# Adding a constant with TensorE in three stages, later scaling, and a new split of the dense work

### What does this kernel compute?

```python
edge_index = jnp.stack([src, dst])
h = jnp.maximum(_layernorm(x, axis=-1), 0.0)
x = x + _L0_gnn_ref(h, edge_index, ...)   # attention over edges, bias, elu
h = jnp.maximum(_layernorm(x, axis=-1), 0.0)
x = x + _L1_gnn_ref(h, edge_index, edge_attr_64, ...)
h = jnp.maximum(_layernorm(x, axis=-1), 0.0)
x = x + _L2_gnn_ref(h, edge_index, edge_type_8, ...)   # relations, layernorm * gamma + beta
h = jnp.maximum(_layernorm(x, axis=-1), 0.0)
x = x + _L3_gnn_ref(h, edge_index, ...)   # attention with self loops, layernorm, relu, + x
```

### What does the change do?

In the stages c0, c1 and a2, TensorE now makes x plus the constant in PSUM bank 4: a matmul with three bf16 parts of the constant (their sum is the fp32 row), then a matmul of x with the identity. VectorE's statistics and ScalarE's relu read the bank; the relu writes the SBUF tile that they read before. In the "a" stages VectorE scales Q and writes the output at the end of a chunk's dense work, behind the statistics of the gathered rows. The two tables split the halves over the stages anew. The set-up makes and stores the three parts.

```diff
--- before.py
+++ after.py
@@ -105,6 +105,7 @@
     be2b = sb("be2b", [P, F], F32)
     be3b = sb("be3b", [P, F], F32)
     cb2 = sb("cb2", [P, F], F32)
+    c0p = sb("c0p", [3, F], BF16)
     heads = sb("heads", [P, 1], F32)
     epsc = sb("epsc", [P, 2], F32)
     STS = [sb(f"STS{i}", [P, NT * 6], F32) for i in range(2)]
...
@@ -305,6 +309,12 @@
             link(dve.tensor_scalar(tB, c0b[:, :], 0.0, -1.0, ALU.max, ALU.add))
             dve.wait_ge(ac, 1)
             link(dve.tensor_tensor(c0b[:, :], tA, tB, ALU.add))
+            link(dve.tensor_copy(c0r, c0b[0:1, :]))
+            for part in range(3):
+                link(dve.tensor_copy(c0parts[part], c0r))
+                if part < 2:
+                    link(dve.tensor_copy(c0back, c0parts[part]))
+                    link(dve.tensor_tensor(c0r, c0r, c0back, ALU.subtract))
             link(dve.tensor_tensor(cb2[:, :], c0b[:, :], be2b[:, :], ALU.add))
 
             dve.wait_ge(pl, 2)
@@ -415,11 +425,13 @@
 
 
     STAGES = ("a0", "c0", "a1", "c1", "a2", "r", "a3")
-    FIRST_STEPS = dict(zip(STAGES, (41, 49, 41, 41, 18, 9, 0)))
-    SECOND_STEPS = dict(zip(STAGES, (0, 44, 10, 49, 44, 44, 9)))
-    BY_POOL = {"a0": (), "c0": ("c0", "xb", "g2", "xh"), "a1": ("xb", "xh"), "c1": ("xb", "g2", "xh"),
+    FIRST_STEPS = dict(zip(STAGES, (41, 49, 24, 49, 32, 4, 0)))
+    SECOND_STEPS = dict(zip(STAGES, (0, 40, 28, 40, 40, 43, 9)))
+    BY_POOL = {"a0": (), "c0": ("xb", "g2", "xh"), "a1": ("xb", "xh"), "c1": ("xb", "g2", "xh"),
                "a2": ("xb", "xh"), "r": ("xb", "xh"), "a3": ()}
     assert sum(FIRST_STEPS.values()) == NDC + 3 and sum(SECOND_STEPS.values()) == NDC + 4
+
+    BY_PE = ("c0", "c1", "a2")
 
     def steps(ph, c):
 
@@ -479,6 +491,22 @@
                     sp.dma_start(X3[d % 4][:, :, :],
                                  T3[EP + d * CH:EP + (d + 1) * CH, :].rearrange("(p g) f -> p g f", g=G)).then_inc(e_ld[d % 4], 16)
 
+    def x1(ph, d):
+
+        return BK[4][:, :].rearrange("p (g f) -> p g f", g=G) if ph in BY_PE else UU[d % 4][:, :, :]
+
+    def dense_pe_x1(te, ph, c):
+        for t1, t2 in steps(ph, c):
+            ok0, d0 = at(t1, 0)
+            if ok0 and ph in BY_PE:
+                s = d0 % 4
+                te.wait_ge(d_ld[s], (d0 // 4) * 16 + 16)
+                at_least(te, d_bnx, d0)
+                at_least(te, d_u, d0)
+                te.matmul(BK[4][:, :], ones3[:, :], c0p[:, :].unsqueeze(1).broadcast_to([3, G, F]), start=True, stop=False)
+                te.matmul(BK[4][:, :], ident[:, :], X[s][:, :, :].rearrange("p g f -> p (g f)"),
+                          start=False, stop=True).then_inc(d_x1, 1)
+
     def first_bias(eng, d):
 
         s = d % 4
@@ -516,7 +544,33 @@
                 dve.scalar_tensor_tensor(SM["nm3"][:, n1 % 4, :], MV["3"][:, n1 % 4, :, 0], -1.0, SM["r3"][:, n1 % 4, :],
                                          ALU.mult, ALU.mult).then_inc(e_nm3, 1)
 
-    def dense_dve_first(dve, ph, c):
+    def scaled_q(dve, n3):
+
+        dve.wait_ge(e_r5, n3 + 1)
+        for g in range(G):
+            last = dve.scalar_tensor_tensor(QF[:, g, :], QF[:, g, :], SM["r5"][:, n3 % 4, g:g + 1],
+                                            be3b[:, :], ALU.mult, ALU.add)
+            if g % 2:
+                last.then_inc(e_o, 1)
+
+    def output_rows(dve, n3):
+
+        dve.wait_ge(e_xh, n3 + 1)
+        o = O[n3 % 3]
+        for h in range(2):
+            two = slice(2 * h, 2 * h + 2)
+            dve.wait_ge(e_o, 2 * n3 + h + 1)
+            dve.scalar_tensor_tensor(o[:, two, :], QF[:, two, :], 0.0, o[:, two, :], ALU.max, ALU.add).then_inc(e_free, 1)
+
+    def dense_dve_late(dve, ph, c):
+
+        for t1, t2 in steps(ph, c):
+            on3, n3 = at(t2, 3)
+            if on3:
+                scaled_q(dve, n3)
+                output_rows(dve, n3)
+
+    def dense_dve_first(dve, ph, c, late=False):
         for t1, t2 in steps(ph, c):
             ok0, d0 = at(t1, 0)
             ok1, d1 = at(t1, 1)
@@ -524,7 +578,7 @@
             on0, n0 = at(t2, 0)
             on2, n2 = at(t2, 2)
             on3, n3 = at(t2, 3)
-            if ok0 and "c0" not in BY_POOL[ph]:
+            if ok0 and ph not in BY_PE:
                 first_bias(dve, d0)
             if ok1:
                 dve.wait_ge(d_u, d1 + 1)
@@ -534,7 +588,7 @@
             if ok0:
                 dve.wait_ge(d_x1, d0 + 1)
                 for g in range(G):
-                    last = dve.bn_stats(BN["x"][:, d0 % 2, g, :], UU[d0 % 4][:, g, :])
+                    last = dve.bn_stats(BN["x"][:, d0 % 2, g, :], x1(ph, d0)[:, g, :])
                 last.then_inc(d_bnx, 1)
             if ok1:
                 dve.wait_ge(d_bnu, d1 + 1)
@@ -556,25 +610,15 @@
                 for g in range(G):
                     last = dve.bn_stats(BN["3"][:, n0 % 2, g, :], X3[n0 % 4][:, g, :])
                 last.then_inc(e_bn, 1)
-            if on3:
-                dve.wait_ge(e_r5, n3 + 1)
-                for g in range(G):
-                    last = dve.scalar_tensor_tensor(QF[:, g, :], QF[:, g, :], SM["r5"][:, n3 % 4, g:g + 1],
-                                                    be3b[:, :], ALU.mult, ALU.add)
-                    if g % 2:
-                        last.then_inc(e_o, 1)
+            if on3 and not late:
+                scaled_q(dve, n3)
             if on0:
                 dve.wait_ge(e_bn, n0 + 1)
                 for g in range(G):
                     last = dve.bn_aggr(MV["3"][:, n0 % 4, g, :], BN["3"][:, n0 % 2, g, :])
                 last.then_inc(e_m, 1)
-            if on3:
-                dve.wait_ge(e_xh, n3 + 1)
-                o = O[n3 % 3]
-                for h in range(2):
-                    two = slice(2 * h, 2 * h + 2)
-                    dve.wait_ge(e_o, 2 * n3 + h + 1)
-                    dve.scalar_tensor_tensor(o[:, two, :], QF[:, two, :], 0.0, o[:, two, :], ALU.max, ALU.add).then_inc(e_free, 1)
+            if on3 and not late:
+                output_rows(dve, n3)
             if ok2 and "xb" not in BY_POOL[ph]:
                 both_biases(dve, d2)
             if on2 and "xh" not in BY_POOL[ph]:
@@ -592,11 +636,8 @@
 
     def dense_pool(pool, ph, c):
         for t1, t2 in steps(ph, c):
-            ok0, d0 = at(t1, 0)
             ok2, d2 = at(t1, 2)
             on2, n2 = at(t2, 2)
-            if ok0 and "c0" in BY_POOL[ph]:
-                first_bias(pool, d0)
             if ok2 and "xb" in BY_POOL[ph]:
                 both_biases(pool, d2)
             if on2 and "xh" in BY_POOL[ph]:
@@ -636,8 +677,10 @@
                 act.wait_ge(d_mx, d0 + 1)
                 act.activation(SM["nm1"][:, d0 % 4, :], MV["x"][:, d0 % 4, :, 0], ACT.Copy, scale=-1.0).then_inc(d_nm1, 1)
                 act.wait_ge(d_nm1, d0 + 1)
+                if ph in BY_PE:
+                    at_least(act, d_x3st[d0 % 4], (d0 // 4) * 16)
                 for g in range(G):
-                    last = act.activation(UU[d0 % 4][:, g, :], UU[d0 % 4][:, g, :], ACT.Relu,
+                    last = act.activation(UU[d0 % 4][:, g, :], x1(ph, d0)[:, g, :], ACT.Relu,
                                           bias=SM["nm1"][:, d0 % 4, g:g + 1])
                 last.then_inc(d_u, 1)
             if ok1:
@@ -858,7 +901,7 @@
                     last.then_inc(d_st, 1)
                     if l == 0:
                         reach(c)
-                    dense_dve_first(dve, ph, c)
+                    dense_dve_first(dve, ph, c, late=True)
                     dve.wait_ge(s_ld[b], (q + 1) * 64)
                     if l == 0:
                         at_least(dve, xs_st[b], q * 16)
@@ -868,6 +911,7 @@
                     last.then_inc(s_st, 1)
                     if l == 0 and c:
                         count(c - 1)
+                    dense_dve_late(dve, ph, c)
                     dense_dve_x3(dve, ph, c)
 
                 def reach(c):
@@ -976,6 +1020,7 @@
                 def body(k, j):
                     b, q = half(j, k)
                     c = k * 4 + j
+                    dense_pe_x1(te, ph, c)
                     if logits:
                         te.wait_ge(d_ldr[b], (q + 1) * (64 if l == 0 else 16))
                         at_least(te, d_xt, c)
@@ -1469,6 +1514,7 @@
 
                 def body(k, j):
 
+                    dense_pe_x1(te, ph, j + 4 * k)
                     if known(j, k) == 0:
                         project(0, k)
                     if known(j, k) != NCH - 1:
...
```

More of the change, by code:

```diff
@@ L161, in program @@
     sparts = [UU[2 + i // 2][0:98, 2 * (i % 2):2 * (i % 2) + 1, :].rearrange("p g f -> p (g f)").bitcast(BF16) for i in range(3)]
+    c0r, c0back = (U3[0][0:1, i, :] for i in range(2))
+    c0parts = [U3[0][0:1, 2, 64 * i:64 * i + 64].bitcast(BF16) for i in range(2)] + [U3[0][0:1, 3, 0:64].bitcast(BF16)]
     bparts = [AR[0:1, 8192 + 256 * i:8448 + 256 * i].bitcast(BF16) for i in range(3)]
@@ L227, in _ @@
                 sp.dma_start(bc3[part:part + 1, :], bparts[part]).then_inc(st0, 16)
```

(3 more changed lines are left out.)

### What did one profiled run look like?

One profiled execution on the slowest core, in us unless ns is written; L12 is line 12 of the kernel. 1 busy time (PEld: TensorE's weight loads), 2 busy tenths in 40 slices (PEclk: granted clock), 3 DMA queues, 4 the chain that ended last, 5 costly groups with the idle time before them and its releaser, 6 DMA issues. The chain is left out here.

```text
span 4136.0 us, 49847 instructions
## 1 busy us (share of the span) xinstructions
PE 2962.2 (72%) x9349; PEld 1469.3 (36%) x9349; DVE 3192.9 (77%) x11343; ACT 2438.3 (59%) x8108; POOL 2269.0 (55%) x2011
## 2 busy tenths in 40 slices
PE   1777771566668985566665665689999889649997
PEld 1333330233333332334433333344444434224443
DVE  3778775999988886898995656579999833379997
ACT  0666660777778885476674666556666656314443
POOL 1777760555547773233335555355555566428887
PEclk8788885677769998677776778789999999869998
DMA  1445442666655554465663344255555555459997
GB/s 37 134 145 150 139 141 81 190 186 186 187 172 165 158 163 128 129 202 181 186 196 115 120 125 128 85 155 169 156 165 162 149 161 157 147 174 343 333 337 239
DMA packets 659689, 690.20 MB, mean 167 GB/s; under 512 B 92762, under 2 KB 451085, under 8 KB 659380
## 3 DMA queue, kind: packets, MB, share of 16 engines
q1 hardware_dynamic: 621748, 611.43, 47.7%
q0 software_dynamic: 37632, 75.59, 6.8%
HBM read 486.12 MB, written 202.18 MB: 166 GB/s over the span
## 5 line engine op out<-in xcount | busy, mean ns | idle before, releaser
L687 PE MATMUL Q<-WW,U3T 128*128 128x256 f32 x1568 | 617.0, 531 | 0.0
L663 ACT ACTIVATE Q<-Q 128x128 f32<-128x128 f32 x784 | 207.7, 265 | 536.4 <-PE Q L687 536.4
L747 POOL DMA_INDIRECT ARENA<-T,GDST x392 | 393.1, 1003 | 195.0 <-issue 108.0
L687 PEld LDWEIGHTS Q<-WW,U3T 128*128 128x128 f32 x1568 | 358.2, 253 | 174.0 <-issue 130.0
L504 POOL TENSOR_TENSOR O<-X,U 128x512 f32<-128x512 f32 x189 | 264.8, 1401 | 266.8 <-ACT U L630 171.4
L498 POOL TENSOR_TENSOR UU<-UU,g2b 128x512 f32<-128x512 f32 x90 | 113.9, 1266 | 484.7 <-ACT UU L622 474.3
L1002 PE MATMUL BK<-ARENA,CC 128*128 128x512 f32 x392 | 244.6, 709 | 179.7 <-ACT ARENA L931 179.7
L679 PE MATMUL BK<-ident,U 128*128 128x128 f32 x784 | 165.0, 348 | 288.7 <-ACT U L630 288.4
L562 DVE SCALAR_TENSOR_TENSOR Q<-Q,SMr,be3b 128x128 f32<-128x128 f32 x784 | 219.7, 347 | 171.2 <-ACT SMr L669 171.1
L622 ACT ACTIVATE UU<-UU,SMnm,SMr 128x128 f32<-128x128 f32 x784 | 321.6, 488 | 27.9 <-DVE SMnm L512 27.9
L630 ACT ACTIVATE U<-X,SMnm,SMr 128x128 f32<-128x128 f32 x784 | 321.2, 485 | 0.0
(11 more groups left out here) (287 smaller groups left out, 8058.4 us busy)
## 6 DMA issues: line engine op xcount, KB each, us to landing
ARENA<-AL SPq DMA_DIRECT2D x296, 256.0 KB
ARENA<-T SPq DMA_DIRECT2D x294, 256.0 KB, 4.0
T<-ARENA SPq DMA_DIRECT2D x196, 256.0 KB
T<-UU SPq DMA_DIRECT2D x196, 256.0 KB, 3.4
X<-T SPq DMA_DIRECT2D x196, 256.0 KB, 4.5
X<-in_x_dram SPq DMA_DIRECT2D x195, 256.0 KB, 4.4
out_dram<-O SPq DMA_DIRECT2D x195, 256.0 KB
ARENA<-AL SPq DMA_DIRECT2D x392, 64.0 KB
```

The lines of the kernel that those rows point to most:

```text
L687: last = te.matmul(Q[:, g, :], U3T[n2 % 2][:, g * P:(g + 1) * P], WW3[:, :], start=False, stop=g % 2 == 1)
L747: pool.indirect_dma_start(out=SR[b][:, g, :], out_offset=None, in_=source, in_offset=bass.IndirectOffsetOnAxis(ap=index[:, c * G + g:c * G ...
```

### How fast was the old version?

| what | value |
|---|---|
| time, median of 3 runs | 4130.61 us (4125.07 to 4133.55) |
| the profiled execution's own time | 4137.81 us |
| span of its profile | 4136.0 us |
| mean granted clock of TensorE | 0.833 |
| busy: TensorE matmuls / VectorE / ScalarE / GpSimd | 2962.2 / 3192.9 / 2438.3 / 2269.0 us |
| stretches, to some 25 us: a0, c0, a1 | 115 to 630, 720 to 1215, 1220 to 1615 us |
| c1, a2, r | 1665 to 2180, 2185 to 2680, 2690 to 3325 us |
| a3, last stage | 3330 to 3580, 3650 to 4110 us |

### What was expected?

VectorE just holds c0 and c1, TensorE and ScalarE a1, a loop of short waits a2. Terms -45 - 25 + 75 - 60 - 27 + 58 + 2 - 15 = -37, about half kept: 4112 us, range 4040 to 4190.

### Faster or slower?

Change in run time: +1.6%.

The changed kernel takes 4195.33 us (median of four runs, 4182.16 to 4198.83), beside 4127.84 us for the kernel before: a ratio of 1.0161, 95% interval 1.0143 to 1.018. It is 67 us slower, above the stated range.

The account below looks back on a forecast made before the run.

Parts of the forecast that it names:

- Moving the addition to TensorE shortens c0 and c1 by 45 us, as VectorE holds them.: In c0 and c1, just held by VectorE, taking additions off VectorE and GpSimd saves 45 us together, including less GpSimd blocking.
- The matmuls of a sum: On TensorE in c1 and a2, two passes of about 0.6 us and a short bf16 one, some 1.5 us.
- TensorE's pause of 3.43 us: In c1, the pause before TensorE's transposes, 3.43 us long, was to hold the added matmuls of some 1.5 us.
- The extra activity lifts TensorE's clock, 25 us.: In c0, c1 and a2, TensorE's added activity should lift its granted clock, counted as 25 us saved.
- The new tables cost 46 us over the five stages.: Second halves moved into a1 add about 75, give back 60 elsewhere; first halves give back 27 and add 58.
- The late scaling gives 15 us back in a1 and a2.: In a1 and a2, scaling at the step's end lets VectorE do statistics before waiting for ScalarE, saving 15 us.
- Set-up 2 us.: The kernel's set-up takes 2 us more.
- The strongest way to a slower end: VectorE's statistics wait some 2 us for TensorE's sum; a loop adds about 0.9 us to 80 steps: 4185 us.

### Why was the prediction wrong?

The main cause of the slower kernel is a new ring of waits in the stages c0 and c1. TensorE makes x plus the constant behind the large matmuls of the block before; VectorE needs that sum for its statistics of x, which in its in-order program stand ahead of the scaling and output that release Q; and the next large matmuls wait for Q. The number that shows it: the changed kernel with nothing but those statistics (and the moments made from them) moved behind the output in c0 and c1 took 4067.36 us in place of 4195.33 us, and TensorE's wait for VectorE ahead of the large matmuls fell from 124.7 to 12.8 us. Of these 128 us, 32 come from the order also when TensorE makes no sum (4167.71 to 4135.95 us); the other 96 appear only with the sum on TensorE. With the sum on TensorE as the only change to the kernel before, it took 4194.8 us.

A second loss is in the rest of the change: with the sum put back on GpSimd and VectorE, and the late scaling and new tables kept, the kernel still took 4167.71 us, 42 above the kernel before. The two losses, 69 and 42 us alone, come to 67 together; why they overlap is open.

Point by point:

- *Moving the addition to TensorE shortens c0 and c1 by 45 us, as VectorE holds them.* This is the step that failed. With the sum moved alone c0 and c1 grew by 29.8 and 24.9 us; on top of the other two changes it cost 28 us. VectorE's busy time did fall, in c1 from 366.94 to 314.79 of 400 us, and in c0 too, from 431.54 to 374.99 of 450, though there the addition had been GpSimd's. But a VectorE busy some 90% of the time was taken to mean that its work sets the time, while the new producer of an operand stood later than the old one. The matmuls of a sum were also priced too low, at 1.5 us; they took 2.2 us on average (66.2 and 216.7 us over 130). Most of all, TensorE's pause of 3.43 us comes after the large matmuls, and VectorE wanted the operand before that: in c1 of the kernel before its statistics of x started at 1907.28, and the large matmuls ended at 1907.51 (start and length in us):

```profile
1905.43 2.08 PE L687 MATMUL Q<-WW,U3T 128*128 128x256 f32 x4
```

- *The extra activity lifts TensorE's clock, 25 us.* Failed for this change: the granted clock fell from 0.72 to 0.69 in c0, from 0.76 to 0.74 in c1 and from 0.80 to 0.73 in a2. The sum is not what lowered it most: moved alone it left 0.72, 0.74 and 0.77, while the late scaling and the new tables without it left 0.69, 0.70 and 0.73. On the same tables the idea is borne out, above all where the ring is open: with the statistics last, the clock in c0 and c1 was 0.69 and 0.73 without the sum on TensorE and 0.77 and 0.81 with it; with them first it was 0.69 and 0.70 without and 0.69 and 0.74 with it.
- *The new tables cost 46 us over the five stages.* Right in sign, too large. Between the kernel with only the late scaling (4143.92 us) and that with late scaling and the new tables (4167.71 us) lie 24 us. a1 grew by 27 us, not by 68. A second half was priced there with all of TensorE's matmul time, while TensorE was busy 88% inside a1 before and 93% after; that the free 12% took up the rest fits, but was not tested. r lost 32 us, where 23 were forecast; c1 and a2 grew by 7 and 9 us, c0 lost 4.5.
- *The late scaling gives 15 us back in a1 and a2.* Wrong sign: alone it took the kernel from 4125.39 to 4143.92 us, with 8.5 us more in a1 and 3.6 in a2.
- *Set-up 2 us.* The first chunk of a0 starts at 105.43 us in place of 101.11, so 4 us. Tables, late scaling and set-up were forecast at 33 us together and measured at 42, since the misses cancel in part; what put the forecast out was the sum, taken as 70 us of gain with its clock.
- *The strongest way to a slower end* was this ring, with a wait of some 2 us for the sum and 4185 us. Its mechanism and its wait came true: 1.6 us in c0 and 2.2 in c1. That 4185 us lies close to 4195.33 is in part luck. It was 72 us of ring on top of a forecast that still held gains that never came; the sum cost 28 us on top of the other changes, and they 42. The ring was given less weight than the gain of busy time, though the trace of the kernel before had the lines for it, the end of the large matmuls and the start of the statistics, and none of that kind for the gain.

### What carries over to other kernels?

When an operation moves to another engine, ask when that engine can start it, behind what it stands in that engine's in-order program, and when the consumer wants it; a pause of the right length at the wrong time is no room. Then follow the new edge round: if it leads through the consumer to what releases the producer's own buffer, it closes a ring, and once the period of the ring is longer than the work of the busiest engine, the ring sets the time of the stage. A long wait is no proof of such a ring by itself: here VectorE waited longest for the sum in a2, 4.0 us each time, and that stage took 480.5 us, beside 485.5 with the sum put back on VectorE. The cure can be one change of order at the consumer: do first what releases the buffer. Here the same offloading cost 28 us with one order and saved 69 us with the other.

### What did the runs show of the hardware?

Small VectorE instructions were held while GpSimd worked. In c1 after the change the variance step, 128 x 4 elements with two operands in SBUF, started at 2008.18 us while GpSimd's product ran from 2007.97 to 2009.24, and it ended at 2009.25:

```profile
2007.97 1.27 POOL L526 TENSOR_TENSOR UU<-UU,g2b 128x512 f32<-128x512 f32 x1 [7.07 <-ACT UU L663]
...
2008.18 1.07 DVE L606 SCALAR_TENSOR_TENSOR SMs<-MVx,MVu 128x4 f32<-128x4 f32 x1
```

Over c1 it took 0.57 us on average, and 0.13 us in the kernel before, where the hold fell on the negated mean (128 x 4, 0.60 us on average) and on the last addition of the first half (1.2 us, later 0.76); which instruction is held changes with the order. The Trainium skill, page "SBUF — State Buffer", section "Who interferes with whom", says that a VectorE instruction with two SBUF inputs contends with a GpSimd instruction that reads SBUF; the trace agrees, with 1.07 us against 0.13.

Reading x from PSUM rather than SBUF cost VectorE next to nothing, 283 ns in place of 275 for one of its statistics, and ScalarE less time than before: its four relus took 1.14 us in place of 1.28 in c1.

The sum's fp32 part, a pair of matmul passes, took 1.12 us at the higher clock (2.4 GHz) and up to 2.08 us at the lower (1.2 GHz) in c0, and the large matmuls of half a block 1.13 us or up to 2.08 in c1. So a fall of the clock lengthens the ring at two places.
